# First attention of a two-layer decoder: the order and the start of the weight loads, and the order of the first products

## The chip, the cores and the metric

One program runs on the eight cores of one Trainium2 chip. Each core takes one of four sequences and every second row of it; all cores load all the weights. The metric is the device time of the slowest core, in microseconds (us). Nothing is exchanged between cores.

## The reference

Two layers of attention and feed-forward on a 256 x 256 input per sequence, each with a residual:

```python
x = x + L0_xattn(layernorm(x), ctx, ctx, mask, ...)  # 32 heads of 8, 8 key groups, causal, softmax
x = x + L0_ffn(layernorm(x), w1, w2, w3)             # ternary weights, activations rounded to 8 bits
x = x + L1_xattn(layernorm(x), ctx, ...)             # 16 heads of 128, rope, RMS norms
x = x + L1_ffn(layernorm(x), ...)                    # 8 experts, low-rank, two of them picked
```

L0_xattn makes `k = ctx @ w_k.T`, `v = ctx @ w_v.T`, `q = layernorm(x) @ w_q.T` and softmax attention over them. L0_ffn rounds its weights to -1, 0, 1 times `mean(|w|)`, so all of w1, w2, w3 has to be read once for the mean before it can be rounded.

## The kernel before, in words

The program is three blocks with a barrier of all engines between them: `first_attention`, `first_ffn`, and one block for the second layer. The change is inside `first_attention`. Every engine has its own list of instructions, written by hand in the order in which it runs them; semaphores order the engines against each other. The names in the profile: PE is TensorE (matmul), DVE VectorE, ACT ScalarE, POOL GpSimd, SP the queue that issues most loads.

- **Loads.** SP issues X, wk, wv, two masks and then, one behind the other, all the large weights: WVC, WKC, w12, w3 (in the profile both w12 and w3 are `raw`), WK, WV, WQ, small tables, WO, WA, WG. ACT issues CT (the context, transposed), wq, cols, wo, bo. POOL issues `tri` and `mask1`.
- **Warm-up.** `keep_warm` (L82) has PE multiply zeros; 9 such matmuls stand at PE's start.
- **First products.** PE makes the keys of the first layer (L521, wk x CT, once `wk0` says that wk *and* wv are in), turns the normalised x (L527), stacks the keys for groups 0 to 3 (L533, into two banks), makes the queries (L564) and the values (L568) and stacks the queries (L539). The stacking needs `kp`, the keys split into three bf16 parts by ACT (L357) and DVE (L427 to L431). DVE copies both banks of stacked keys to `Km` (L436), then splits the queries (L445 to L449). With that done, the loop over the 8 key groups starts (L581 first): maxima, their transposition, scores, exponentials.
- **POOL.** Besides building constants, POOL splits each weight of the later layers in place into two bf16 halves (L842, called from L338 and L343): first CTS from CT (L335, L337), then WVC, WKC, WK, WV, WQ, the rope tables, WO, WA, each when its load is in. The block ends for all engines only when POOL is through.
- **Ternary weights.** While the loop runs, ACT (L399) and DVE (L489) sum |w12| and |w3|. Behind its last maxima, DVE turns w12 and w3 into the rounded W12 and W3: nine `tensor_scalar` from on-chip memory (SBUF) to SBUF (L500, L503, L506), with a wait on itself behind the third and the sixth. After these, DVE finishes the second half of the attention (`attended(1)`, L475 and L476), which PE's last transposes (L675) and output product (L681) need.

Of the kernel before, what the change touches and what calls it, by code (L numbers as in the profile page):

```python
# [228 lines left out]
def first_attention(p):  # L229
# [13 lines left out]
    with ExitStack() as c:  # L243
# [21 lines left out]
        (s_x, s_ct, s_wk, s_wq, s_wo, s_m, s_cols, s_eng, s_zero, s_pick, s_var, s_sd, s_xn, s_dch, s_tr, s_xT, s_v, s_va, s_k, s_khi, s_kp, s_q, s_qhi, s_qp,  # L265
         s_valid, s_st, s_sk, s_kk, s_aq, s_cts, s_a, s_fa, s_nt, s_mr, s_s, s_e, s_pv, s_ot, s_t, s_ao, s_aoT, s_aot, s_y, s_xr, s_tern, s_abs, s_warm, s_tot) = \
            p.sems(c, "x0 ct0 wk0 wq0 wo0 m0 cols0 eng0 zero0 pick0 var0 sd0 xn0 dch0 tr0 xT0 v0 va0 k0 khi0 kp0 q0 qhi0 qp0 "
                      "valid0 st0 sk0 kk0 aq0 cts0 a0 fa0 nt0 mr0 s0 e0 pv0 ot0 t0 ao0 aoT0 aot0 y0 xr0 tern0 abs0 warm0 tot0")
        p.spent = range(s_x.num, s_tot.num + 1)

        with nc.Block() as block:  # L271
            @block.sync
            def _(sp):
                sp.dma_start(p.X[:, :, :], a["x"].rearrange("(t p) d -> p t d", p=P)).then_inc(s_x, 16)
                sp.dma_start(wk[:, :, :], a["wk0T"].rearrange("(k p) n -> p k n", p=P)).then_inc(s_wk, 16)
                sp.dma_start(wv[:, :, :], a["wv0T"].rearrange("(k p) n -> p k n", p=P)).then_inc(s_wk, 16)
                sp.dma_start(mask_i[:, :], a["mask_tok"]).then_inc(s_m, 16)
                sp.dma_start(mask_r[KR:KR + 1, :], a["mask_row"]).then_inc(s_m, 16)
                load_weights(p, sp, "WVC WKC")
                sp.dma_start(p.w12, a["w12T"].rearrange("(k p) n -> p k n", p=P)).then_inc(p.loaded["w12"], 16)  # L280
                sp.dma_start(p.w3, a["w3T"].rearrange("(k p) n -> p k n", p=P)).then_inc(p.loaded["w3"], 16)
                load_weights(p, sp, "WK WV WQ")
                sp.dma_start(p.ropeK[:, :, :], a["ropeK"]).then_inc(p.loaded["rope"], 16)
                sp.dma_start(p.ropeQ[:, :, :], a["ropeQ"]).then_inc(p.loaded["rope"], 16)
                sp.dma_start(p.qkw[:, :], a["qkw"]).then_inc(p.loaded["qkw"], 16)
                sp.dma_start(p.sel[:, :, :], a["sel"]).then_inc(p.loaded["sel"], 16)
                sp.dma_start(p.confT[:, :, :], a["confT"].rearrange("(k p) e -> p k e", p=P)).then_inc(p.loaded["conf"], 16)
                sp.dma_start(p.confb[:, :], a["confb"]).then_inc(p.loaded["conf"], 16)
                sp.dma_start(p.wealth[:, :], a["wealth"]).then_inc(p.loaded["conf"], 16)
                load_weights(p, sp, "WO WA WG")  # L290

            @block.gpsimd
            def _(g):
# [51 lines left out]
            @block.scalar  # L345
            def _(act):
                act.dma_start(CT[:, :, :], a["ctxT"].rearrange("(k p) n -> p k n", p=P)).then_inc(s_ct, 16)
                act.dma_start(wq[:, :, :], a["wq0T"].rearrange("(k p) n -> p k n", p=P)).then_inc(s_wq, 16)
                act.dma_start(cols[:, :], a["cols"]).then_inc(s_cols, 16)
                act.dma_start(wo[:, :, :], a["wo0T"].rearrange("(k p) n -> p k n", p=P)).then_inc(s_wo, 16)  # L350
                act.dma_start(bo[:, :], a["bo0"]).then_inc(s_wo, 16)
# [59 lines left out]
            def _(v):  # L411
# [21 lines left out]
                def keys(b):  # L433
                    v.wait_ge(s_sk, b + 1)
                    for e in range(2):
                        v.tensor_scalar(Km[:, e, 2 * b:2 * b + 2, :], bank[4 + b][0:ROWS, :].rearrange("p (g n) -> p g n", g=2),  # L436
                                        cols[:, e:e + 1], cols[:, 2 + e:3 + e], ALU.mult, ALU.add).then_inc(s_kk, 1)

                v.wait_ge(s_cols, 16)
                keys(0)  # L440
                keys(1)

                for h in range(2):
                    v.wait_ge(s_qhi, h + 1)
                    v.scalar_tensor_tensor(qr[:, h, :], bank[3 - h][:, 0:S], HD0 ** -0.5, qp[:, 0, h, :], ALU.mult, ALU.subtract).then_inc(s_qp, 1)  # L445
# [68 lines left out]
            @block.tensor  # L514
            def _(pe):
                pe.wait_ge(s_warm, 1)
                keep_warm(p, pe, bank[7][:, :], 9)
                pe.wait_ge(s_ct, 16)
                pe.wait_ge(s_wk, 32)
                for k in range(KD):  # L520
                    mm = pe.matmul(bank[1][0:KR, 0:S], wk[:, k, :], CT[:, k, :], start=(k == 0), stop=(k == KD - 1))  # L521
                mm.then_inc(s_k, 1)
# [22 lines left out]
                def stacks(step):  # L545
                    nonlocal jobs
                    for kind, i in JOBS[step]:
# [4 lines left out]
                        (stack_queries if kind == "q" else stack_keys)(i, bank[6 + jobs % 2], s_st)  # L552
                        jobs += 1

                pe.wait_ge(s_pick, 2 * len(TERMS0) + 1)
                pe.wait_ge(s_kp, 3)
                pe.wait_ge(s_valid, 4)
                for b in range(2):
                    stack_keys(b, bank[4 + b], s_sk)
# [6 lines left out]
                for t in range(TB):  # L566
                    for k in range(KD):
                        mm = pe.matmul(bank[0][:, t * KR:(t + 1) * KR], CT[:, k, t * P:(t + 1) * P], wv[:, k, :], start=(k == 0), stop=(k == KD - 1))  # L568
                mm.then_inc(s_v, 1)
                pe.wait_ge(s_qp, 3)  # L570
                stacks(0)
                pe.wait_ge(p.loaded["tri"], 16)
# [1221 lines left out]
```

## Time and profile before

| | |
|---|---|
| median of 3 runs | 207.63 us (207.59 to 208.06) |
| the profiled execution | 207.99 us |
| its span on the slowest core (6), first to last instruction | 206.2 us |
| spans of the 8 cores | 203.0 to 206.2 us |
| PE busy | 183.4 us (89%) |
| DVE busy | 139.4 us (68%) |
| ACT busy | 95.8 us (46%) |
| POOL busy | 94.6 us (46%) |
| loaded | 20.61 MB |

A span runs from a core's first to its last instruction; the execution's own time is 1.8 us longer than the slowest span. Times inside the trace count from the start of the core's span. A group of instructions that follow each other is one row in a timeline: its start, its length, engine, line, operation, what it writes and reads, and in brackets how long the engine had been idle and what ended that.

### The profile page before, as it was taken

Reading aid. Unit: us, or ns where it says so; the run is one execution under the profiler, and the core shown is the slowest. Engines: PE = TensorE matmul, PEld = TensorE weight load, DVE = VectorE, ACT = ScalarE, POOL = GpSimd, SP = SyncE. Lnnn points to the kernel's source line nnn. Section 1 sums busy time; section 2 is a strip of 40 time slices with the busy share of each in tenths; the row PEclk is TensorE's granted clock in tenths of the full one; section 3 lists DMA queues with packets and bytes.
Section 4 is the critical chain, followed back from the end, with each engine's and each line's share of the span. In section 5 each row is a group of like instructions: output and inputs, shape, how many; then the busy total and the mean of one; then the engine's idle time right before and its main releaser. Section 6 shows DMA issues by size and latency. Waiting matters only on the chain.

```text
span 206.2 us, 3895 instructions; the slowest of 8 cores (203.0 to 206.2 us)
## 1 busy us (share of the span) xinstructions
PE 183.4 (89%) x1521; PEld 133.0 (64%) x1521; DVE 139.4 (68%) x316; ACT 95.8 (46%) x197; POOL 94.6 (46%) x111
## 2 busy tenths in 40 slices
PE   7069889999799799969899988999999999999994
PEld 2038665764546474529785566677876997888872
DVE  6356589685597569855998657858465761856673
ACT  2010349985634563523438567564637464322320
POOL 8996338999200000034068999999990000000000
PEclk9855899999999999999999999999999999999999
DMA  5999999990000000019999200000000000000000
GB/s 152 228 307 337 316 271 332 312 298 34 2 3 0 0 0 0 3 51 279 295 307 343 80 0 0 3 0 0 3 2 0 3 3 0 3 0 2 3 0 25
DMA packets 11608, 20.61 MB, mean 100 GB/s; under 512 B 1732, under 2 KB 7494, under 8 KB 11334
## 3 DMA queue, kind: packets, MB, share of 16 engines
q1 hardware_dynamic: 10374, 19.48, 30.5%
q10 hardware_dynamic: 928, 0.79, 1.5%
q0 software_dynamic: 288, 0.10, 0.4%
q8 instruction: 12, 0.20, 0.4%
q14 instruction: 6, 0.05, 0.1%
HBM read 20.33 MB, written 0.13 MB: 99 GB/s over the span
## 4 chain that ended last, share of the span: by engine, by line
PE 38%; DVE 9%; ACT 7%; issue 2%; DVEq 0%
PE d L1664 9%; PE d L1679 4%; PE c L1283 3%; ACT E L1032 3%; PE c L1315 3%; PE c L1258 2%; PE d L1613 2%; DVE ropeT L1129 2%; PE d L1599 1%; PE c L1270 1%; PE d L85 1%; ACT ropeT L1040 1%; PE d L1673 1%; PE c L1237 1%; PE c L1302 1%
## 5 line engine op out<-in xcount | busy, mean ns | idle before, releaser
L842 POOL TENSOR_TENSOR kv_room<-kv_room 128x512 bf16<-128x512 f32 x6 | 6.5, 1118 | 30.5 <-DVE xn L109 20.4
L468 DVE TENSOR_REDUCE NM<-pair 128x2 bf16<-128x512 f32 (+1 forms) x24 | 15.8, 688 | 5.9 <-PE pair L583 3.8
L1664 PE MATMUL d<-zm,WB 128*128 128x256 bf16 x168 | 19.3, 273 | 0.0
L1664 PEld LDWEIGHTS d<-zm,WB 128*128 128x128 bf16 x168 | 16.3, 98 | 1.9
L1032 ACT ACTIVATE E<-c,bias,rq 128x512 f32<-128x512 f32 x16 | 12.3, 773 | 4.9 <-DVE bias L1120 4.9
L1129 DVE TENSOR_TENSOR ropeT<-c,ropeT 128x512 bf16<-128x512 f32 x16 | 10.7, 685 | 5.6 <-ACT ropeT L1040 5.6
L842 POOL TENSOR_TENSOR WB<-WB 128x448 bf16<-128x448 f32 x16 | 14.3, 937 | 0.0
L1040 ACT ACTIVATE ropeT<-c 128x512 bf16<-128x512 f32 x16 | 9.2, 598 | 9.4 <-PE c L1270 9.4
L1258 PE MATMUL c<-kv_room,QT 128*128 128x512 bf16 x48 | 13.0, 388 | 0.1
L85 PE MATMUL pair<-warm 128*128 128x512 bf16 x36 | 10.8, 443 | 1.3 <-POOL warm L294 1.3
L79 ACT ACT_TABLE_LOAD x8 | 10.3, 1283 | 3.4 <-issue 3.3
L1283 PE MATMUL c<-kv_room,ropeT 128*128 128x128 bf16 x144 | 10.1, 219 | 1.2 <-DVE ropeT L1129 1.2
L1283 PEld LDWEIGHTS c<-kv_room,ropeT 128*128 128x128 bf16 x144 | 8.9, 96 | 2.8 <-DVE ropeT L1129 1.8
L1115 DVE TENSOR_REDUCE nm<-c 128x1 f32<-128x512 f32 x16 | 10.5, 682 | 0.1
L1679 PE MATMUL d<-WQ,WDA 128*128 128x256 bf16 x84 | 10.3, 273 | 0.0
L1270 PE MATMUL c<-identf,E 128*128 128x128 f32 x64 | 9.1, 273 | 0.0
L393 ACT ACTIVATE kv_room<-pair 128x512 f32<-128x512 f32 x15 | 8.0, 619 | 2.5 <-PE pair L607 2.5
L1679 PEld LDWEIGHTS d<-WQ,WDA 128*128 128x128 bf16 x84 | 8.1, 98 | 1.3 <-DVE WQ L1556 0.2
L842 POOL TENSOR_TENSOR WQ<-WQ 128x4096 bf16<-128x4096 f32 x1 | 7.0, 7017 | 4.1 <-DMA WQ<-WQ_in 4.1
L481 DVE CAST Qt<-pair 2x512 bf16<-2x512 f32 x8 | 5.6, 697 | 3.9 <-PE pair L597 3.8
L372 ACT ACTIVATE Qt<-pair,cols 99x512 bf16<-99x512 f32 x8 | 5.6, 708 | 5.4 <-PE pair L539 5.4
L716 POOL MEMSET less<- 128x1 f32 x1 | 0.1, 103 | 17.3 <-POOLq L271 17.3
(310 smaller groups left out, 486.5 us busy)
## 6 DMA issues: line engine op xcount, KB each, us to landing
WB<-WB_in SPq DMA_DIRECT2D x1, 3584.0 KB, 16.3
WQ<-WQ_in SPq DMA_DIRECT2D x1, 2048.0 KB, 15.9
WO<-WO_in SPq DMA_DIRECT2D x1, 2048.0 KB, 19.8
WG<-WG_in SPq DMA_DIRECT2D x1, 1792.0 KB, 15.4
WDA<-WDA_in SPq DMA_DIRECT2D x1, 1792.0 KB, 25.3
raw<-w12T_in SPq DMA_DIRECT2D x1, 1408.0 KB, 14.3
WA<-WA_in SPq DMA_DIRECT2D x1, 1024.0 KB, 22.6
WD<-WD_in SPq DMA_DIRECT2D x1, 896.0 KB, 20.0
```

The lines of the kernel that those rows point to most:

```text
L85: pe.matmul(out, p.warm[:, 0:P], p.warm[:, :], start=True, stop=True)
L468: v.tensor_reduce(out, src, AX.X, ALU.max, negate=True).then_inc(s_fa, 1)
L842: return g.tensor_tensor(half(words, 1), words_f32(words), half(words, 0), ALU.subtract)
L1032: act.activation(E[:, u % 2, h, :], Sb(h)[:, :], ACT.Exp, bias=bias[:, u % 2, h:h + 1], scale=rq[:, 1, REP1 * u + h:REP1 * u + h + 1], acc ...
L1040: act.activation(PTs[:, i % 4, 0, :], turned(u, k)[:, :], ACT.Copy).then_inc(s_phi, 1)
L1115: ch.add(v.tensor_reduce(nm[:, u % 2, h:h + 1], Sb(h)[:, :], AX.X, ALU.max, negate=True))
L1129: v.tensor_tensor(PTs[:, i % 4, 1, :], turned(u, k)[:, :], PTs[:, i % 4, 0, :], ALU.subtract).then_inc(s_plo, 1)
L1258: pe.matmul(Sb(h)[:, :], half(QT[:, REP1 * u + h, :, :], x), half(p.KT[:, u, :, :], y), start=(i == 0), stop=False)
L1270: mm = pe.transpose(turned(u, k)[:, h * P:(h + 1) * P], E[:, u % 2, h, k * P:(k + 1) * P], p.identf[:, :])
L1283: mm = pe.matmul(bank[6][:, h * P:(h + 1) * P], PTs[:, i % 4, x, h * P:(h + 1) * P], half(p.V[:, k, u * HD1:(u + 1) * HD1, :], y), start=( ...
L1664: mm = pe.matmul(lora(m, w), half(p.WB[:, w, t, m * P:(m + 1) * P, :], x), zm[:, y, w, t, :], start=(i == 0), stop=(i == 3 * ET1 - 1))
L1679: mm = pe.matmul(ranks(t), half(p.WDA[:, m, t * P:(t + 1) * P, :], x), HW[:, y, m, :], start=(m == 0 and i == 0), stop=(m == MT1 - 1 and i ...
```

## The change

- SP now issues X, wq, the two masks, and then **waits for wk** before it issues anything else. The first large loads are w3 and w12; WVC, WKC, WK and WV follow, then wo and bo (before on ACT's queue), WQ and the rest as before.
- ACT issues CT, **wk**, cols, **wv**. wv has a semaphore of its own, and PE's first product waits for wk and CT only.
- PE warms up with **15** matmuls, makes the values right behind the transposes, stacks the keys of groups 0 and 1, makes the queries, then stacks the keys of groups 2 and 3. The waits on the copied keys and on the values are moved into the loop.
- The copy of the second bank of stacked keys to `Km` goes from DVE to ACT, ahead of ACT's copies of the stacked queries.
- POOL **waits until DVE has split both halves of the queries** (`s_qp`, 6) before it makes CTS; all its splits of weights stand behind this.

SP's list, its first rows before the change (a DMA row names what it fills):

```order
L274 DMA X<-x_in 128x2x256
L275 DMA wk<-wk0T_in 128x2x64
L276 DMA wv<-wv0T_in 128x2x64
L277 DMA mask_i<-mask_tok_in 128x2
L278 DMA mask_r<-mask_row_in 1x256
L181 DMA WVC<-WVC_in 128x2x512
L181 DMA WKC<-WKC_in 128x2x512
L280 DMA raw<-w12T_in 128x2x1408
L281 DMA raw<-w3T_in 128x6x256
L181 DMA WK<-WK_in 128x2x512
L181 DMA WV<-WV_in 128x2x512
L181 DMA WQ<-WQ_in 128x2x2048
```

and after it:

```order
L276 DMA mask_r<-mask_row_in 1x256
L277 DMA mask_i<-mask_tok_in 128x2
L279 DMA raw<-w3T_in 128x6x256 [waits wk0]
L280 DMA raw<-w12T_in 128x2x1408
L181 DMA WVC<-WVC_in 128x2x512
L181 DMA WKC<-WKC_in 128x2x512
L181 DMA WK<-WK_in 128x2x512
L181 DMA WV<-WV_in 128x2x512
L283 DMA wo<-wo0T_in 128x2x256
L284 DMA bo<-bo_in 1x256
L181 DMA WQ<-WQ_in 128x2x2048
```

Everything from w3 on stands behind a wait; the same bytes stand ahead of WQ in either order, with wo's among them.

PE's list, from its second row to the stacked queries, before:

```order
L85 MATMUL pair<-warm 128x512 x8
L521 MATMUL pair<-CT,wk 64x256 [waits wk0,ct0]
L527 MATMUL pair<-identf,xn 128x128 [waits xn0,eng0]
L533 MATMUL pair<-kp,pick_words 99x256 [waits valid0,kp0,pick0]
L533 MATMUL pair<-kp,pick_words 99x256 x11
L564 MATMUL pair<-xT,wq 128x256 [waits xT0,wq0]
L568 MATMUL pair<-wv,CT 128x64 x4
L539 MATMUL pair<-qp,pick_words 99x256 [waits qp0]
```

and after:

```order
L85 MATMUL pair<-warm 128x512 x14
L526 MATMUL pair<-CT,wk 64x256 [waits wk0,ct0]
L532 MATMUL pair<-identf,xn 128x128 [waits xn0,eng0]
L563 MATMUL pair<-wv,CT 128x64 [waits wv0]
L538 MATMUL pair<-kp,pick_words 99x256 [waits valid0,kp0,pick0]
L538 MATMUL pair<-kp,pick_words 99x256 x5
L573 MATMUL pair<-xT,wq 128x256 [waits xT0,wq0]
L538 MATMUL pair<-kp,pick_words 99x256 x6
L544 MATMUL pair<-qp,pick_words 99x256 [waits qp0]
```

The values moved ahead of the stacked keys, and half of the stacked keys behind the queries. The diff, without what these rows show:

```diff
@@ sync
+                sp.wait_ge(s_wk, 16)
+                sp.dma_start(p.w3, a["w3T"].rearrange("(k p) n -> p k n", p=P)).then_inc(p.loaded["w3"], 16)
+                sp.dma_start(p.w12, a["w12T"].rearrange("(k p) n -> p k n", p=P)).then_inc(p.loaded["w12"], 16)
                 load_weights(p, sp, "WVC WKC")
...
@@ gpsimd
                 g.wait_ge(s_ct, 16)
+                g.wait_ge(s_qp, 6)
                 g.tensor_copy(p.CTS[:, 0, :, :], CT[:, :, :]).then_inc(s_cts, 1)
@@ scalar
                 act.wait_ge(s_cols, 16)
+                act.wait_ge(s_sk, 2)
+                for e in range(2):
+                    act.activation(Km[:, e, 2:4, :], bank[5][0:ROWS, :].rearrange("p (g n) -> p g n", g=2), ACT.Identity,
+                                   scale=cols[:, e:e + 1], bias=cols[:, 2 + e:3 + e]).then_inc(s_ka, 1)
@@ vector
                 keys(0)
-                keys(1)
@@ tensor
-                keep_warm(p, pe, bank[7][:, :], 9)
+                keep_warm(p, pe, bank[7][:, :], 15)
                 pe.wait_ge(s_ct, 16)
-                pe.wait_ge(s_wk, 32)
+                pe.wait_ge(s_wk, 16)
...
-                pe.wait_ge(s_kk, 2 * 2)
-                pe.wait_ge(s_va, 1)
                 for s in range(G0 + 2):
+                    if s == 0:
+                        pe.wait_ge(s_kk, 2)
+                        pe.wait_ge(s_ka, 2)
+                    if s == 2:
+                        pe.wait_ge(s_va, 1)
```

## Rows read from the trace of the kernel before

**Rows 1.** Spans and granted clock of two of the cores.

```profile
core 5: 204.5 us, clock 1.000
core 6: 206.2 us, clock 0.967
```

**Rows 2.** Timeline of PE on core 6, up to the loop's first matmul.

```profile
1.30 4.02 PE L85 MATMUL pair<-warm 128*128 128x512 bf16 x9 [1.30 <-POOL warm L294]
10.33 1.94 PE L521 MATMUL pair<-CT,wk 128*64 128x256 f32 x4 [5.00 <-DMA wv<-wv0T_in]
...
15.23 2.77 PE L533 MATMUL pair<-kp,pick_words 65*99 65x256 bf16 x12 [1.92 <-issue]
17.79 3.62 PE L564 MATMUL pair<-xT,wq 128*128 128x256 f32 x8
...
24.50 0.38 PE L581 MATMUL pair<-tri,identb 128*128 128x512 bf16 x1 [0.28 <-ACT Qt L372]
```

**Rows 3.** Timeline of PE on core 2.

```profile
15.47 1.89 PE L564 MATMUL pair<-xT,wq 128*128 128x256 f32 x8
...
21.23 0.38 PE L581 MATMUL pair<-tri,identb 128*128 128x512 bf16 x1 [0.28 <-ACT Qt L372]
```

**Rows 4.** One window of core 6: busy time of each engine, PE's granted clock, DMA.

```profile
8.00:10.30 2.30, 0.00 (x0) 0.00 (x1) 0.00 (x0) 0.00 (x0) 2.30 (x7) 0.72 1.00 287
```

**Rows 5.** Timeline of DVE on core 6 before the loop.

```profile
5.95 1.37 DVE L109 TENSOR_SCALAR xn<-X,ln_mv,ln_rs 128x256 f32<-128x256 f32 x2
10.39 0.29 DVE L423 TENSOR_SCALAR kp<-mask_r 1x256 bf16<-1x256 int32 x1 [3.07 <-DMA mask_r<-mask_row_in]
...
13.80 1.33 DVE L431 TENSOR_TENSOR kp<-kr,kp 64x256 bf16<-64x256 f32 x1
16.83 2.97 DVE L436 TENSOR_SCALAR Km<-pair,cols 99x512 bf16<-99x512 f32 x4 [1.70 <-PE pair L533]
...
20.62 0.29 DVE L447 CAST qp<-qr 128x256 bf16<-128x256 f32 x1
```

**Rows 6.** SP's queue on core 6: start and length of one issue.

```profile
1.22 0.45 SPq L275 DMA_DIRECT2D wk<-wk0T_in  x1
```

**Rows 7.** DMA issues of core 6: size, us from issue to landing.

```profile
raw<-w12T_in SPq DMA_DIRECT2D x1, 1408.0 KB, 14.3
...
wk<-wk0T_in SPq DMA_DIRECT2D x1, 64.0 KB, 4.5
```

**Rows 8.** Timeline of DVE and of POOL on core 3.

```profile
17.42 1.55 DVE L447 CAST qp<-qr 128x256 bf16<-128x256 f32 x1
...
16.93 1.89 POOL L842 TENSOR_TENSOR WKC<-WKC 128x1024 bf16<-128x1024 f32 x1
```

**Rows 9.** Timeline of POOL on core 6.

```profile
14.82 2.07 POOL L842 TENSOR_TENSOR WVC<-WVC 128x1024 bf16<-128x1024 f32 x1
...
31.93 7.02 POOL L842 TENSOR_TENSOR WQ<-WQ 128x4096 bf16<-128x4096 f32 x1 [4.10 <-DMA WQ<-WQ_in]
...
42.47 7.01 POOL L842 TENSOR_TENSOR WO<-WO 128x4096 bf16<-128x4096 f32 x1
49.44 3.59 POOL L842 TENSOR_TENSOR WA<-WA 128x2048 bf16<-128x2048 f32 x1
```

**Rows 10.** Timeline of POOL and of DVE on core 5.

```profile
33.11 7.02 POOL L842 TENSOR_TENSOR WQ<-WQ 128x4096 bf16<-128x4096 f32 x1 [3.94 <-DMA WQ<-WQ_in]
...
50.62 3.59 POOL L842 TENSOR_TENSOR WA<-WA 128x2048 bf16<-128x2048 f32 x1
...
56.17 2.75 DVE L500 TENSOR_SCALAR raw<-raw,inv 128x1408 f32<-128x1408 f32 x3
```

**Rows 11.** Timeline of DVE on core 6, the ternary weights and behind.

```profile
57.97 2.75 DVE L500 TENSOR_SCALAR raw<-raw,inv 128x1408 f32<-128x1408 f32 x3
...
64.69 0.25 DVE L475 RECIPROCAL rinv<-pair 128x16 f32<-128x16 f32 x1
```

**Rows 12.** Timeline of PE on core 6, the end of the attention.

```profile
64.38 1.47 PE L870 MATMUL pair<-CTS,WKC 128*128 128x256 bf16 x12
65.81 0.66 PE L675 MATMUL pair<-identf,xn 128*128 128x128 f32 x4
...
67.16 1.99 PE L681 MATMUL pair<-wo,wq 128*128 128x256 f32 x8
```

More of the change, by code:

```diff
@@ L264, in first_attention @@
         bank = [p.pair[i // 2][:, i % 2 * 512:(i % 2 + 1) * 512] for i in range(8)]
[L265 to L268, printed above, removed]
+        (s_x, s_ct, s_wk, s_wv, s_wq, s_wo, s_m, s_cols, s_eng, s_zero, s_pick, s_var, s_sd, s_xn, s_dch, s_tr, s_xT, s_v, s_va, s_k, s_khi, s_kp, s_q, s_qhi, s_qp,
+         s_valid, s_st, s_sk, s_kk, s_ka, s_aq, s_cts, s_a, s_fa, s_nt, s_mr, s_s, s_e, s_pv, s_ot, s_t, s_ao, s_aoT, s_aot, s_y, s_xr, s_tern, s_abs, s_warm, s_tot) = \
+            p.sems(c, "x0 ct0 wk0 wv0 wq0 wo0 m0 cols0 eng0 zero0 pick0 var0 sd0 xn0 dch0 tr0 xT0 v0 va0 k0 khi0 kp0 q0 qhi0 qp0 "
+                      "valid0 st0 sk0 kk0 ka0 aq0 cts0 a0 fa0 nt0 mr0 s0 e0 pv0 ot0 t0 ao0 aoT0 aot0 y0 xr0 tern0 abs0 warm0 tot0")
         p.spent = range(s_x.num, s_tot.num + 1)
@@ L274, in _ @@
                 sp.dma_start(p.X[:, :, :], a["x"].rearrange("(t p) d -> p t d", p=P)).then_inc(s_x, 16)
-                sp.dma_start(wk[:, :, :], a["wk0T"].rearrange("(k p) n -> p k n", p=P)).then_inc(s_wk, 16)
-                sp.dma_start(wv[:, :, :], a["wv0T"].rearrange("(k p) n -> p k n", p=P)).then_inc(s_wk, 16)
+                sp.dma_start(wq[:, :, :], a["wq0T"].rearrange("(k p) n -> p k n", p=P)).then_inc(s_wq, 16)
+                sp.dma_start(mask_r[KR:KR + 1, :], a["mask_row"]).then_inc(s_m, 16)
                 sp.dma_start(mask_i[:, :], a["mask_tok"]).then_inc(s_m, 16)
-                sp.dma_start(mask_r[KR:KR + 1, :], a["mask_row"]).then_inc(s_m, 16)
+                sp.wait_ge(s_wk, 16)
+                sp.dma_start(p.w3, a["w3T"].rearrange("(k p) n -> p k n", p=P)).then_inc(p.loaded["w3"], 16)
+                sp.dma_start(p.w12, a["w12T"].rearrange("(k p) n -> p k n", p=P)).then_inc(p.loaded["w12"], 16)
                 load_weights(p, sp, "WVC WKC")
-                sp.dma_start(p.w12, a["w12T"].rearrange("(k p) n -> p k n", p=P)).then_inc(p.loaded["w12"], 16)
-                sp.dma_start(p.w3, a["w3T"].rearrange("(k p) n -> p k n", p=P)).then_inc(p.loaded["w3"], 16)
-                load_weights(p, sp, "WK WV WQ")
+                load_weights(p, sp, "WK WV")
+                sp.dma_start(wo[:, :, :], a["wo0T"].rearrange("(k p) n -> p k n", p=P)).then_inc(s_wo, 16)
+                sp.dma_start(bo[:, :], a["bo0"]).then_inc(s_wo, 16)
+                load_weights(p, sp, "WQ")
                 sp.dma_start(p.ropeK[:, :, :], a["ropeK"]).then_inc(p.loaded["rope"], 16)
@@ L347, in _ @@
                 act.dma_start(CT[:, :, :], a["ctxT"].rearrange("(k p) n -> p k n", p=P)).then_inc(s_ct, 16)
[L348 removed]
+                act.dma_start(wk[:, :, :], a["wk0T"].rearrange("(k p) n -> p k n", p=P)).then_inc(s_wk, 16)
                 act.dma_start(cols[:, :], a["cols"]).then_inc(s_cols, 16)
[L350 to L351 removed]
+                act.dma_start(wv[:, :, :], a["wv0T"].rearrange("(k p) n -> p k n", p=P)).then_inc(s_wv, 16)
                 act.wait_ge(s_eng, 3)
@@ L553, in stacks @@
                         jobs += 1
+                pe.wait_ge(s_wv, 16)
+                for t in range(TB):
+                    for k in range(KD):
+                        mm = pe.matmul(bank[0][:, t * KR:(t + 1) * KR], CT[:, k, t * P:(t + 1) * P], wv[:, k, :], start=(k == 0), stop=(k == KD - 1))
+                mm.then_inc(s_v, 1)
                 pe.wait_ge(s_pick, 2 * len(TERMS0) + 1)
@@ L557, in _ @@
                 pe.wait_ge(s_valid, 4)
-                for b in range(2):
-                    stack_keys(b, bank[4 + b], s_sk)
+                stack_keys(0, bank[4], s_sk)
                 pe.wait_ge(s_wq, 16)
@@ L565, in _ @@
                     mm.then_inc(s_q, 1)
[L566 to L569, printed above, removed]
+                stack_keys(1, bank[5], s_sk)
                 pe.wait_ge(s_qp, 3)
```

## The prediction

> **What bounds the kernel now.** I read the spans of the cores first, then each engine's timeline up to the end of the attention, then the one place where POOL and DVE use the same memory. The slowest core is 6 with 206.2 us [rows 1], and the reader is to see that the cores differ in when they start the loop over the key groups: core 6 at 24.50 [rows 2], core 2 at 21.23 [rows 3]. What happens before that is a chain: PE ends its 9 warm-up matmuls at 5.3, waits 5.00 us until wv is in, and starts the key product at 10.33 [rows 2]. The idle time also costs the clock: the mean granted clock of 8.0 to 10.3 is 0.72 [rows 4], which is 1.3 us of the 2.3 at the half level (1.2 GHz), so it fell at about 9.0, 3.7 us after PE's last work. At that level L564 takes 3.62 us; on core 2, at the full level, 1.89 [rows 2, 3].
>
> From the loop on, core 6 has a fixed rhythm: 33.47 us from its first matmul to DVE's first ternary instruction L500 (24.50 to 57.97), then 6.72 us of nine ternary instructions until DVE is free for L475 [rows 2, 11]. PE is then already through with what doesn't need DVE: L870 ends at 65.85, 7.9 us behind L500's start, and L675 follows at once [rows 12]. DVE is as late as PE there, so a delay of the ternary work is a delay of the kernel. From L500's start to the end it is 148.2 us on core 6 (206.2 - 57.97) and 148.3 on core 5 (204.5 - 56.17) [rows 1, 10, 11].
>
> **The front gets shorter.** wk landed at 1.22 + 4.5 = 5.7 [rows 6, 7]; the new place, second on ACT's queue, is about the same. The 15 warm-up matmuls end between 6.6 and 8.0 (six more, at 0.22 or 0.45 us each by 4.02 / 9 [rows 2]). I take 6.6, so the key product starts 3.7 us earlier, and the pause of 5 us is gone, and with it the half clock. Behind it, at the full level, L521 and L564 lose half of 1.94 and 3.62 (1.0 and 1.7 [rows 2, 3]); of L533's 2.77, half the matmuls move behind the queries and the rest go at double speed (2.0); two of L436's four copies go to ACT (1.5 of 2.97, the ACT copies running beside the split of the queries); L431, 1.33 us where its neighbours of similar size take 0.3 to 0.4 (CAST L447: 0.29), loses 0.9 [rows 5]. That is 3.7 + 7.1 = 10.8, less 0.9 for the values now ahead of the keys and the waits that open between: the loop starts 9.9 us earlier on core 6, at 14.6. The masks held DVE until 10.39 [rows 5]; they stand one issue earlier now and without a large load behind. If they still come at 9, the loop starts at 16.3. Cores whose X comes late would start at 16 to 16.5. Range 14.5 to 18.
>
> w12 and w3, 2.2 MB, are issued at about 5.8 and go first. ACT wants w12 some 3 us into the loop, at 17.8. At the 287 GB/s of [rows 4] they take 7.6 us, from 7 to 14.6; before, w12 landed 14.3 us after its issue with WVC and WKC ahead [rows 7], 20.1 if that held again. I take the nearer, 15 to 17.5: hidden.
>
> **What POOL does does not get shorter.** POOL's chain hangs on WQ's landing: split of WQ from 31.93, tables, WO from 42.47, WA until 49.44 + 3.59 = 53.03, 21.1 us in all [rows 9]; on core 5, the latest shown, 33.11 to 54.21 [rows 10]. The new wait of POOL on the split queries ends near 15, ahead of the landing of WVC, and delays nothing. WQ itself cannot come earlier: the same bytes stand ahead of it, and SP issues none of the large ones until 5.7. What is allowed to move before is X, CT, wq, wk, wv and tri, 0.93 MB or 3.2 us at 287 GB/s [rows 4]. Bounds of the delay: 0 and 3 us; I take 0.7, as the queues hold data for most of the wait.
>
> **The two now meet.** Before, POOL was through at 53.03 and the ternary work began at 57.97. After, DVE gets to L500 at 14.6 + 33.47 = 48.1 on core 6 (49.9 on a core that starts at 16.4), while POOL is in WO and then WA until 53.7. Do they disturb each other? CAST L447, SBUF to SBUF like L500, takes 0.29 us alone [rows 5] and 1.55 on core 3, where it starts inside POOL's split of WKC (16.93 to 18.82) and ends at 18.97, just behind it [rows 8]. So DVE stood for the whole of POOL's instruction. The other way round, POOL's WVC takes 2.07 where the equal WKC takes 1.89 [rows 8, 9], beginning when the L431 that had waited for its forerunner was let in [rows 5]. L500 runs 1408 elements in 0.92 us, 1.5 per ns, while L109 and L447 show what such instructions do beside POOL; I take all nine as exclusive against POOL's splits. The maxima in the loop ran beside WQ's 7 us split in the fixed rhythm above, so they are not hurt.
>
> The Trainium skill, page SBUF — State Buffer, section Who interferes with whom, says that VectorE and GpSimd share a pair of ports under an exclusive lock for a whole instruction, and that cast and tensor_scalar can ask for it while tensor_reduce never does on trn2. By that rule the sum below stands; without it the time would be that of the third rival.
>
> So L500 waits for WO's end, and WA's split comes in behind WO or at one of DVE's two waits on itself, 3.59 us wherever it falls. WO's rest, WA and the ternary work run one after the other on one port, and DVE is free as if L500 had started at WA's end. This no longer depends on the front, as long as the loop starts before 53.7 - 33.5 = 20.
>
> Core 5 is then the last: 54.21 + 0.7 + 0.1 for handing over = 55.0; + 148.3 = 203.3.
>
> **A second cost: PE's clock.** On core 5 PE would be through with L870 at 15.4 + 33.5 + 7.9 = 56.8, and DVE with `attended(1)` at 55.0 + 6.7 + 1.1 = 62.8: 6 us idle where the trace has none [rows 12]. An idle stretch of 5.0 us cost the clock at the front [rows 2, 4]. L675 and L681 then start at the half level: at most 0.5 + 1.7 = 2.2 us more (0.66 and 1.99 [rows 12], the second the shape of L564: 1.89 against 3.62), at least the 0.5. At the front the first warm-up matmuls ran 4.02 us before the rest sped up, and L681 begins 1.35 behind L675 in [rows 12], so half to all of it is slow: 1.6.
>
> The Trainium skill, page TensorE: Matmul & The Clock Gate, Part 1, says likewise that TensorE falls to 1.2 GHz when left idle and returns only after work; a kernel in which it doesn't is my second case.
>
> Sum: 203.3 + 1.6 = 204.9 of span; the execution's time is 207.99 - 206.2 = 1.8 more: **206.7 us**. The median of the runs, 207.63, is 0.36 below the profiled one, which I leave to the range: 0.9 us or 0.45% faster.
>
> **Rivals.**
> 1. *Port-bound, clock lost for a while* (the forecast): 206.7, own range 205.4 to 208.1 (delay of WQ 0 to 1.5, clock 0.5 to 2.2). Chance 0.55.
> 2. *Port-bound, but the clock stays or returns at once*, for instance because PE's idle stretch is shorter, the loop starting at 18: 206.7 - 1.6 = 205.1. For: the masks may be late. Against: even then the stretch is 3.3 us, near the 3.7 after which it fell. Chance 0.12.
> 3. *DVE keeps the port through all nine instructions*, or is not kept out: L500 waits only for WO, 51.3 on core 5, and the span is 51.3 + 148.3 = 199.6, 201.4 us; without any contention 198 to 200. For: L431 was let in at the first change of instruction on core 6. Against: DVE empties twice in the nine, and WA stands ready. Chance 0.16.
> 4. *Slower: the clock doesn't come back before the feed-forward.* Decides if it is still low some 5 us after L675 starts. Then L681 is slow to its end (0.6 more), and the context products that open the next block, L870 among them (1.47 [rows 12]), take double; the two lines and four warm matmuls are 1.3 + 1.5 + 0.9 = 3.7 us of PE there, of which half to all counts: 209 to 211. For: at the front the half level lasted from 9.0 until past the end of L564 at 21.4. Against: that stretch had pauses and small matmuls. A delay of WQ by 3 us would also end here, at 209. Chance 0.12.
> 5. *The front does not get shorter*: wk or the masks come as late as before, the held weights then late too; 207.6. Against: nothing large is left beside them. Chance 0.05.
>
> **The numbers.** A measurement tells this kernel from an unchanged one at about 0.3%, 0.6 us: below 207.0 is faster, above 208.25 slower. Faster: 0.62 of case 1 (0.34), cases 2 and 3 (0.28): 0.62. Slower: case 4 and a tenth of case 1 and 5: 0.14. The rest, 0.24, is same. Range: 201.5, where half of case 3 is in, to 208.6, which leaves out half of case 3 and most of case 4.
>
> **What would show it.** The loop's first matmul at 14.5 to 18 on every core, L521's successor at the full level. WQ's split beginning at 32 to 34.5. L500's group (three) 5 us or more instead of 2.75, or a long one in L503's. WA's split beginning late if DVE was let in first. L675 preceded by 3.5 to 6 us idle, a granted clock of 0.5 there, L681 at 2.5 to 3.6. Wrong would be: L500 at its 2.75 beside WO's split; WQ landing over 2 us later; a wait of ACT for w12; or a later stage of different length, of which the rows say nothing.

## The result and the profile after

| | before | after |
|---|---|---|
| median | 207.61 us (207.49 to 208.06, 4 runs) | 209.57 us (208.76 to 211.74, 4 runs) |
| ratio, 95% interval | 1 | 1.0111 (1.0073 to 1.0148) |
| the profiled execution | 207.99 us | 208.76 us |

The change makes the kernel 1.1% slower, where 206.7 us was forecast. Some executions of every kernel are disturbed, with a lower granted clock on some cores and a longer time: the medians are over all executions, the ratios over the undisturbed ones, of which one kernel in experiment 8 has just two. The line numbers in the rows below are each kernel's own. First the spans of the changed kernel, which answer to [rows 1]:

```profile
core 0: 207.0 us, clock 0.984
core 1: 199.8 us, clock 0.991
core 2: 205.7 us, clock 0.983
core 3: 200.1 us, clock 1.000
```

Cores 4 to 7 have 202.8, 205.8, 202.9 and 205.7. Before, all lay within 203.0 to 206.2. Now one core of each pair of neighbours is 2.8 to 7.2 us behind the other. The question is what the late four have in common.

PE on core 6 (first three rows) against [rows 2], then the loop's first matmul on core 0:

```profile
6.51 1.05 PE L526 MATMUL pair<-CT,wk 128*64 128x256 f32 x4 [0.42 <-DMA wk<-wk0T_in]
...
10.08 1.89 PE L573 MATMUL pair<-xT,wq 128*128 128x256 f32 x8
...
14.90 0.38 PE L587 MATMUL pair<-tri,identb 128*128 128x512 bf16 x1 [0.33 <-ACT Qt L379]
```

```profile
16.47 0.38 PE L587 MATMUL pair<-tri,identb 128*128 128x512 bf16 x1 [0.33 <-ACT Qt L379]
```

The front is 9.6 us shorter on core 6, at the full clock (1.89 for eight matmuls, not 3.62). The spread is not made there: the loop starts at 14.9 to 17.1 everywhere, and core 3, which starts it at 16.37, 0.1 us before core 0, ends 6.9 us before it. It is made by the loads. SP's queue on core 0 (first row) and core 1: start and length of the issue that the wait for wk holds back.

```profile
7.45 0.37 SPq L279 DMA_DIRECT2D raw<-w3T_in  x1
```

```profile
6.33 0.37 SPq L279 DMA_DIRECT2D raw<-w3T_in  x1
```

Windows of core 0, then of core 1: the last three columns are the granted clock, the busy share of the DMA engines and GB/s.

```profile
6.00:8.00 2.00, 0.55 (x3) 0.33 (x3) 1.56 (x7) 0.30 (x1) 2.00 (x8) 1.00 0.45 85
8.00:10.00 2.00, 2.00 (x15) 1.50 (x13) 1.67 (x5) 0.97 (x2) 2.00 (x6) 1.00 0.00 0
10.00:12.00 2.00, 1.06 (x9) 1.02 (x9) 0.92 (x3) 0.00 (x0) 1.85 (x7) 1.00 0.73 225
```

```profile
6.00:8.00 2.00, 2.00 (x12) 1.03 (x11) 1.94 (x4) 0.38 (x1) 2.00 (x8) 1.00 0.29 67
8.00:10.00 2.00, 1.57 (x16) 1.46 (x15) 1.25 (x4) 0.60 (x1) 2.00 (x6) 1.00 0.92 299
10.00:12.00 2.00, 2.00 (x13) 1.73 (x11) 1.65 (x3) 0.39 (x1) 1.85 (x8) 1.00 1.06 429
```

Core 0 issues w3 1.1 us after core 1 and then moves 0 GB/s for two more microseconds while its neighbour moves 299 and then 429. With 241 and 335 in the next two microseconds core 1 is ahead by about 1.2 MB at 14 us; between 20 and 40 us both move alike (321 and 314 GB/s). At that rate 1.2 MB are 3.7 us, and WQ comes 6.0 us apart; what makes the other 2.3 us is not shown. POOL shows what comes of it, core 0 and then core 1, against [rows 9, 10]:

```profile
36.04 7.02 POOL L851 TENSOR_TENSOR WQ<-WQ 128x4096 bf16<-128x4096 f32 x1 [4.83 <-DMA WQ<-WQ_in]
46.58 7.01 POOL L851 TENSOR_TENSOR WO<-WO 128x4096 bf16<-128x4096 f32 x1
53.55 3.59 POOL L851 TENSOR_TENSOR WA<-WA 128x2048 bf16<-128x2048 f32 x1
```

```profile
30.05 7.02 POOL L851 TENSOR_TENSOR WQ<-WQ 128x4096 bf16<-128x4096 f32 x1 [4.79 <-DMA WQ<-WQ_in]
...
48.17 3.60 POOL L851 TENSOR_TENSOR WA<-WA 128x2048 bf16<-128x2048 f32 x1
```

WQ's split starts at 34.7 to 36.0 on cores 0, 2, 5, 7 and at 30.1 to 31.3 on the others. The other executions have no trace, but their spans show one late core in each pair too, not always the same (200.0 and 206.2, 205.8 and 200.6, 201.8 and 205.6, 209.9 and 201.7). The Trainium skill, page HBM Reference, section Specifications (TRN2), says that two neighbouring cores share one memory's bandwidth and that one alone gets well above its share. The trace agrees in kind: core 1 moved 383 to 394 GB/s from 9 to 10 us, while core 0 moved nothing, and each about 320 later with both at work.

DVE on core 0, where the port decides, against [rows 11]:

```profile
49.53 4.08 DVE L501 TENSOR_SCALAR mean<-mean 128x3 f32<-128x3 f32 x1
53.65 0.18 DVE L502 RECIPROCAL inv<-mean 128x3 f32<-128x3 f32 x1
53.86 5.83 DVE L505 TENSOR_SCALAR raw<-raw,inv 128x1408 f32<-128x1408 f32 x3
```

An instruction of three elements per partition lasts until WO's split ends (53.59), and the first ternary group takes 5.83 in place of 2.75, since WA's split has come in. PE on core 0 then, against [rows 12]:

```profile
56.36 1.47 PE L879 MATMUL pair<-CTS,WKC 128*128 128x256 bf16 x12
64.79 1.11 PE L684 MATMUL pair<-identf,xn 128*128 128x128 f32 x4 [6.96 <-DVE xn L481]
...
66.98 2.91 PE L690 MATMUL pair<-wo,wq 128*128 128x256 f32 x8
71.15 1.51 PE L866 MATMUL pair<-WVC,CTS 128*128 128x512 bf16 x6 [1.26 <-PEq L271]
72.50 1.47 PE L879 MATMUL pair<-CTS,WKC 128*128 128x256 bf16 x12
```

6.96 us idle, then 1.11 and 2.91 in place of 0.66 and 1.99: the clock's price is 1.4 us. The granted clock is 0.50 from 64.5 to 69.0 and 0.98 in the microsecond behind.

### The profile page after: what moved, and what is told of

It reads as the page before. It is cut to its first block, busy times and chain, and to the rows that moved or that the text cites. A ratio compares the mean times of both kernels' runs of the same rounds, so it can differ in the third digit from the quotient of the medians.

```text
span 207.0 us, 3898 instructions; the slowest of 8 cores (199.8 to 207.0 us)
## 1 busy us (share of the span) xinstructions
PE 180.1 (87%) x1517; PEld 131.3 (63%) x1527; DVE 143.9 (70%) x314; ACT 97.2 (47%) x199; POOL 94.8 (46%) x111
## 4 chain that ended last, share of the span: by engine, by line
PE 38%; DVE 9%; ACT 7%; issue 2%; DVEq 0%
PE d L1673 9%; PE d L1688 4%; PE c L1292 3%; ACT E L1041 3%; PE c L1324 3%; PE d L1622 2%; PE c L1267 2%; DVE ropeT L1138 2%; PE d L1608 1%; PE c L1279 1%; ACT ropeT L1049 1%; PE d L85 1%; PE d L1682 1%; PE c L1246 1%; PE c L1311 1%
## 5 line engine op out<-in xcount | busy, mean ns | idle before, releaser
L1673 PEld LDWEIGHTS d<-zm,WB 128*128 128x128 bf16 x168 | 16.3, 98 | 1.9
L85 PE MATMUL pair<-warm 128*128 128x512 bf16 x39 | 11.4, 435 | 1.8 <-POOL warm L297 1.3
L1267 PE MATMUL c<-kv_room,QT 128*128 128x512 bf16 x44 | 12.1, 387 | 0.4
L85 PEld LDWEIGHTS pair<-warm 128*128 128x128 bf16 x42 | 4.4, 112 | 6.9 <-issue 3.1
L1480 ACT ACTIVATE WQ<-hw 128x256 bf16<-128x256 f32 x7 | 2.9, 417 | 10.2 <-DVE hw L1561 10.2
## 6 DMA issues: line engine op xcount, KB each, us to landing
WG<-WG_in SPq DMA_DIRECT2D x1, 1792.0 KB, 14.6
WD<-WD_in SPq DMA_DIRECT2D x1, 896.0 KB, 18.8
```

The source lines that it names most:

```text
L85: pe.matmul(out, p.warm[:, 0:P], p.warm[:, :], start=True, stop=True)
L1267: pe.matmul(Sb(h)[:, :], half(QT[:, REP1 * u + h, :, :], x), half(p.KT[:, u, :, :], y), start=(i == 0), stop=False)
L1673: mm = pe.matmul(lora(m, w), half(p.WB[:, w, t, m * P:(m + 1) * P, :], x), zm[:, y, w, t, :], start=(i == 0), stop=(i == 3 * ET1 - 1))
```

## The experiments

Each ratio is to the kernel before on the same chip.

**1. No wait of SP.** The changed kernel with one line less.

```diff
-                sp.wait_ge(s_wk, 16)
```

> The changed kernel with SP's wait for wk taken out; every order stays. Theory: the wait makes one core of each neighbouring pair (0 and 1, 2 and 3, 4 and 5, 6 and 7) start its large loads 1.0 to 1.9 us before the other; in the trace of the changed kernel the later one then moves nothing for 2 us or more and lands WQ 3.6 to 6 us behind its neighbour (POOL's split from 36.04 on core 0, 30.05 on core 1). Without the wait the pairs start together again and WQ's split begins at 30.5 to 33.5 on all eight cores, as before the change. The loop starts a little later (15 to 17.5 in place of 14.9 to 16.5), which stays hidden, and the time is 205.5 to 207.0. Rival A: WQ is late because wo stands ahead of it and w3, w12 first; then the split still begins at 34 or later on four cores and the time stays at 208.5 to 210. Rival B: without the wait wk itself comes late (behind w3 and w12) and the loop starts at 19 or later; the time is then 206.5 to 208.

Measured 207.11 us, ratio 0.9984 (0.9950 to 1.0017). WQ's split begins at 30.9 to 33.4; on cores 0 and 1:

```profile
33.38 7.02 POOL L850 TENSOR_TENSOR WQ<-WQ 128x4096 bf16<-128x4096 f32 x1 [5.82 <-DMA WQ<-WQ_in]
```

```profile
32.33 7.02 POOL L850 TENSOR_TENSOR WQ<-WQ 128x4096 bf16<-128x4096 f32 x1 [4.37 <-DMA WQ<-WQ_in]
```

The pairs are level to within 1.1 us, the time 0.1 us above the expected range. The order of the loads, which stayed, is not the cause: rival A falls. The time also lies in rival B's range, but the loop started at 17.1 to 18.8, later than expected and earlier than rival B's 19, and still short of the 20 up to which, by the prediction, the start doesn't count.

**2. The wait, ending at one time on all cores.**

```diff
                 sp.wait_ge(s_wk, 16)
+                sp.wait_ge(s_pick, 13)
```

> The changed kernel, with SP waiting for wk and, besides, for POOL's thirteenth pick (the end of L321 in the changed kernel, 8.2 to 8.4 us on every core and later than any core's wk). So all cores issue w3 within 0.3 us of each other, at 8.4. Theory: what unbalances a pair is the difference of 1.0 to 1.9 us in the time of issue; with an even start WQ's split begins within 1.5 us on the two cores of each pair, at 32.5 to 35 on all, and the time is 207.0 to 208.5 (the even case pays 1 to 2 us of empty queues on the cores that led). Rival: one core of a pair is served ahead whenever both ask at once from an empty start; then four cores still land WQ 3 us or more behind the other four and the time stays at 209 to 210.5.

Measured 210.31 us, 1.0124 (1.0078 to 1.0169). w3 is issued at 8.38 to 8.57, and the pairs are within 1.9 us of each other (35.50 and 35.58 on cores 0 and 1), so the difference of issue is what parts them. But all of them are late, at 34.1 to 36.2, as late as the late four of the changed kernel: the price of queues that had run empty was underestimated, and the time came out in the rival's range without the rival's four late cores. From 8 to 10 us cores 0 and 1 moved 13 and 23 GB/s; the first bytes of all cores came 0.8 to 1.3 us behind the issue, against 1.8 to 2.9 us on the late cores of the changed kernel, whose neighbours were already loading.

**3. The old kernel with the wait.**

```diff
+                sp.wait_ge(s_wk, 32)
                 load_weights(p, sp, "WVC WKC")
```

> The kernel before with one line more: SP waits for wk and wv before WVC, the first large load; all orders stay as they were. Theory: the wait alone unbalances the pairs: the two cores of a pair issue WVC 0.5 us or more apart, and one lands WQ 3 us or more behind the other (POOL's split 30.5 to 32 against 34 to 37). The loop starts earlier than before (17 to 21 in place of 21 to 24.5), so the ternary work, at 51 to 54.5, meets POOL's WA, which ends at 52 to 57. Time 206.5 to 209.5. Rival: the imbalance belongs to the new order (w3 and w12 first, wo on SP's queue); then WQ's split begins at 31 to 34 on all eight cores, and the time is 204.5 to 206.5.

Measured 207.56 us, 1.0008 (0.9982 to 1.0035). Cores 0 and 1 part by 3.7 us (34.85 and 31.13), cores 2 and 3 not at all (33.56, 33.54), the others by 1.4 and 1.7, where 3 us or more in every pair were expected. The loop starts at 19.9 to 22.0, 1.3 to 2.5 us earlier than before (21.2 to 24.5), but on cores 0, 2 and 3 the ternary work now begins just 0.3 us behind WA's end: there, what the front gives, the late WQ takes. On the slowest core of this trace, 5, it doesn't: the ternary work starts at 57.36, 1.2 us behind WA's end, and DVE had waited 1.1 us for w3.

**4. Bytes under way during the wait.**

```diff
+                load_weights(p, sp, "WVC WKC")
                 sp.wait_ge(s_wk, 16)
                 sp.dma_start(p.w3, ...)
...
-                load_weights(p, sp, "WVC WKC")
```

> The changed kernel with WVC and WKC (0.5 MB each) issued ahead of SP's wait for wk; w3, w12 and the rest stay behind it. Theory: the wait costs because the queues run empty from about 7 us until 1 to 2.6 us behind the next issue; with 1 MB under way they don't, so the two cores of a pair stay level, WQ's split begins at 31 to 33.5 on all eight, and the time is 206.0 to 207.5 (POOL's WA still meets the ternary work). wk may land 0.5 to 1.5 us later, which stays hidden. Rival: the imbalance comes from the wait itself, whatever is under way; four cores at 34 or later, 208.5 to 210.

Measured 206.07 us, 0.9940 (0.9915 to 0.9965). WQ's split begins at 31.1 to 34.1. The wait is the same and w3 is issued at times just as different (6.5 to 8.9), 1.6 us apart on cores 0 and 1, whose splits of WQ are 0.5 apart: what costs is that the queues run dry. The price is at the front, where wv and the masks come late and the loop starts at 17.2 to 21.2.

**5. PE kept warm ahead of its wait for the second half of the attention.**

```diff
+                keep_warm(p, pe, bank[2][:, :], 16)
                 pe.wait_ge(s_ao, 2 * TB)
```

> The changed kernel with 16 warm-up matmuls (3.5 us at the full clock) of PE ahead of its wait for the second half of the attention, in which it was idle for 3.9 to 7.0 us on six cores. Theory of the clock: with the idle stretch cut to under 3.5 us the clock stays full, L684 takes 0.66 and L690 1.99 on all cores in place of up to 1.11 and 3.51; 0.5 to 1.9 us less on the slow cores, time 207.8 to 209.0. Rival: DVE's lateness alone decides and the clock is no term: time unchanged, 209.2 to 209.9.

Measured 208.34 us, 1.0048 (1.0018 to 1.0079), 1.2 us less than the changed kernel. PE on core 5 of this run:

```profile
64.03 0.66 PE L685 MATMUL pair<-identf,xn 128*128 128x128 f32 x4 [2.38 <-DVE xn L481]
...
65.37 1.99 PE L691 MATMUL pair<-wo,wq 128*128 128x256 f32 x8
```

The time is in the expected range, but the reason given for it is shown only in part. Core 5 kept the clock. The other three cores on which WQ was late didn't, although PE was idle for only 2.5 to 3.0 us before L685: core 7 needed 3.68 for L691, cores 1 and 2 1.11 and 1.12 for L685 and 2.27 and 2.38 for L691. So idle time under 3.5 us did cost the clock, and the 1.2 us are a difference of two medians taken on two chips, of which the rows show a part as the clock's.

**6. POOL's splits moved off the ternary work.** Three places for both splits were tried in the changed kernel (a fourth, for WA alone, is experiment 8), the first this one:

```diff
@@ first block
-                split_weights(p, g, "WO WA")
+                g.wait_ge(s_tern, 12)
+                split_weights(p, g, "WO")
@@ feed-forward's block
+                g.wait_ge(s_q, TB)
+                split_weights(p, g, "WA")
```

> The changed kernel with POOL's splits of WO and WA moved behind DVE's nine ternary instructions: WO waits for the ninth of them, WA stands in the feed-forward's block behind DVE's L757 (line of the kernel before: the rounding of q). Theory: the ternary work was delayed by the shared port alone, so its first group (L505) takes 2.75 us on every core and starts as soon as the loop is through, at 48 to 50.5, also on the cores where WQ is late; L684 follows PE's own work at once, at the full clock. Slowest span 199.5 to 202, time 201.3 to 203.8. Rival A: something else on the late cores (a load that comes late, not POOL) holds the ternary work or PE; time 205 to 209. Rival B: WO's split of 7 us, now at 55 to 62, holds DVE's work behind it or the block's end; time 204 to 207.

Measured 205.23 us, 0.9906 (0.9877 to 0.9935). L505 takes 2.75 on all cores and starts at 48.4 to 50.3, although WQ is 2.6 us or more behind the neighbour's on four of them. But WO's split ends at 64.23 on core 1 and holds the block's end (rival B), and WA's holds DVE again: `sa<-qs,mean`, two instructions, 3.72 in place of 0.36.

The second place has both splits in the feed-forward's block:

> The changed kernel with the same move: WO behind the rounding of q, WA behind the rounding of h, both in the feed-forward's block. With the splits behind the ternary work (205.2 us) WO's split of 7.02 us ended at 62.3 to 64.2, after PE's last product of the block (L690, ended by 61.1 on most cores), and PE's first matmuls of the next block came 2 to 3 us later than they could, on five cores at the half clock. Theory: with WO out of that block the block ends 1.2 us behind L690 and the next starts at 62.3 at the full clock; 2 to 3.3 us less, 202.0 to 203.3. Rival: DVE's instructions in the feed-forward are held by the splits (WO takes 7 us from 67.5, the rounding of h begins at 74.5); 203.5 to 206.

Measured 207.57 us, 1.0002 (0.9983 to 1.0022): worse than the first place by 2.3 us, and worse than the rival's range. The rival named the right kind of loss and not the size. DVE and POOL on core 1:

```profile
67.48 7.14 DVE L763 TENSOR_SCALAR sa<-qs,mean 128x2 f32<-128x2 f32 x2
```

```profile
67.46 7.02 POOL L854 TENSOR_TENSOR WO<-WO 128x4096 bf16<-128x4096 f32 x1 [3.55 <-DVE q L760]
```

The third has WO begin behind these two instructions:

> The changed kernel with POOL's splits of WO and WA in the feed-forward's block, WO now behind `sa` (DVE's two instructions of 128x2 elements behind the rounding of q) and WA behind the rounding of h. In the run with WO one step earlier these two, 0.36 us in other runs, took 7.14 us: the split of 7.02 had begun beside them. Theory: the lock hit only them; the large ones behind read PSUM or are not of the kind that waits, but for the rounding of h, 0.3 us at most. So 5.5 to 6 us less than 207.57: 201.5 to 202.5, which is the port's and the clock's price taken out of the change. Rival: other instructions of DVE are held in their place, the hqT of L763 first; 203.5 to 207.

Measured 207.19 us, 0.9958 (0.9930 to 0.9985): the rival's case, with another instruction than it named. PE waits for that one and, on seven of the eight cores, pays with the clock as well (2.50 to 3.75 us for L919; 1.96 on core 0). DVE, POOL, then PE on core 1:

```profile
68.66 0.19 DVE L910 RECIPROCAL krms<-krms 128x8 f32<-128x8 f32 x1
68.89 5.58 DVE L912 TENSOR_TENSOR kv_room<-identf,krms 128x1024 f32<-128x1024 f32 x1
```

```profile
66.37 7.02 POOL L854 TENSOR_TENSOR WO<-WO 128x4096 bf16<-128x4096 f32 x1 [4.02 <-DVE sa L763]
```

```profile
74.61 3.75 PE L919 MATMUL pair<-kv_room,ones 128*128 128x512 f32 x4 [3.50 <-DVE kv_room L912]
```

The reciprocal, from SBUF too, was not held; the product of two SBUF tensors was. The Trainium skill, page SBUF — State Buffer, section Who interferes with whom, says that a DVE instruction with two SBUF inputs contends with a GpSimd instruction that reads SBUF. The 5.58 us in place of 1.23 agree.

In the kernel before, the second and third place were tried as controls:

> The kernel before with POOL's splits of WO and WA moved into the feed-forward's block: WO behind DVE's rounding of q, WA behind its rounding of h. Theory: in the kernel before POOL is through with WA at 53 to 54.2 and the ternary work begins at 56 to 58, so nothing meets and nothing is gained: 207.2 to 208.2, no difference. Rival A: POOL disturbs the loop itself and its absence shows: 205 to 207. Rival B: in the new place the splits hold DVE in the feed-forward: 208.5 to 210.

> The kernel before with the same move of the two splits. Theory: nothing met in the kernel before, so nothing is gained: 207.0 to 208.2. The 214 us of its sibling with WO behind the rounding of q was the one held instruction (7 us). Rival: POOL's work disturbs the loop as such; 205 to 206.5.

Measured 214.08 us, 1.0286 (1.0239 to 1.0333), and 213.07 us, 1.0263 (1.0227 to 1.0299). Both expectations fell, the first beyond even its rival B: there was nothing to gain, and the same two instructions are held in the traces (`sa` 7.14 us, L903 5.58), against a loss of 6.5 and 5.5 us.

**7. The same places without SP's wait.** The first and the third:

> Both edits at once: no wait of SP for wk, and POOL's splits of WO and WA behind the ternary work. Theory: with the splits moved, WQ's landing is off the path, so taking the wait out gives nothing more; the loop starts up to 1 us later on the slower cores. Time within 1 us of the kernel with the splits moved alone, 201.3 to 204.5. Rival: the pair's imbalance also costs later stages (WO, WG, WB); then this one is 1 to 2 us faster than that.

> The same without SP's wait for wk. Theory: the wait is worth the front: without it wk comes late on some cores (PE waited up to 2.5 us for it, the loop began at 16.4 to 21.2, against 14.9 to 16.8 with the wait), and with the port free that is a delay of the end. The slowest core 1.5 to 3.5 us later than with the wait: 203 to 205.5. Rival: the wait's gain and its unbalanced loads cancel; within 0.5 us of the kernel with the wait.

Measured 208.60 us, 1.0039 (1.0005 to 1.0074), and 209.79 us, 1.0104 (1.0075 to 1.0133): 3.4 and 2.6 us more than with the wait. The first expectation fell. The second had the delay right (1.5 to 3.5 us later than with the wait) and the time wrong, as its partner took 207.19 us and not 201.5 to 202.5. PE on core 0 of the first shows why:

```profile
11.90 1.97 PE L563 MATMUL pair<-wv,CT 128*128 128x64 f32 x8 [3.01 <-DMA wv<-wv0T_in]
...
14.94 3.28 PE L573 MATMUL pair<-xT,wq 128*128 128x256 f32 x8
...
21.15 0.38 PE L587 MATMUL pair<-tri,identb 128*128 128x512 bf16 x1 [0.96 <-ACT Qt L379]
```

wv is late, the clock falls, the loop starts at up to 21.15 (22.75 in the second). With POOL out of the way that front is on the path, and there the wait does pay.

**8. WA alone behind the ternary work, with three orders of loading.**

```diff
-                split_weights(p, g, "WO WA")
+                split_weights(p, g, "WO")
+                g.wait_ge(s_tern, 12)
+                split_weights(p, g, "WA")
```

> The changed kernel with WA alone moved behind the ternary work, once more beside a usable run of the kernel before (six executions so far: 204.26 to 206.32). Theory: 204.3 to 206.0, so the move gives back some 4 us of the changed kernel's 209.57, and 1 to 2 us of WQ's lateness stay, since one core of each pair still begins WO at 44.6 to 46.2. Rival: 207 or more.

Measured 205.54 us, 0.9889 (0.9825 to 0.9954). With the loads of experiment 4 as well:

> The same move of WA in the kernel with WVC and WKC issued ahead of the wait (206.07 us). Theory: level loads end WO's split at 48.2 to 51.7, the loop is through at 50.7 to 54.7, so the ternary work hardly waits; the end is set by the start of the loop (17.2 to 21.2) alone. Less than the kernel it is made from by 1.5 to 3 us: 203.2 to 204.6. Rival: the late starts of the loop (wv and the masks behind the large loads) eat it; 205 to 206.

Two executions count, 204.58 and 205.30 us, too few for a ratio: WO's end is early, but the loop starts at 16.3 to 19.6, the rival's case in part. So the small loads were put first and one weight left ahead (lines in brackets stand for loads that the diff moves or passes by):

```diff
@@ sync
+                (masks)
                 sp.dma_start(wq ...)
-                (masks)
+                load_weights(p, sp, "WVC")
                 sp.wait_ge(s_wk, 16)
                 (w3, w12)
-                load_weights(p, sp, "WVC WKC")
-                load_weights(p, sp, "WK WV")
+                load_weights(p, sp, "WKC WK WV")
@@ scalar
                 (CT, wk)
+                (wv)
                 (cols)
-                (wv)
```

> The kernel with WVC alone ahead of the wait, the masks and wv early, and WA behind the ternary work, once more, beside a usable run of the kernel before (its one such execution so far took 202.98 us, its cores 198.1 to 201.2). Theory: level loads and a short front hold at once; 202.5 to 204.0, faster than before by 1.7 to 2.4%. Rival: that execution was a lucky one, and in others a pair parts as before; 204.5 to 206.

Measured **202.80 us, 0.9755 (0.9700 to 0.9811)**: faster than both kernels. WQ's splits are 0.9 to 2.3 us apart within a pair, and the loop starts at 14.9 to 17.3. The slowest core is 3, at 201.2 us; its POOL, then DVE, then PE:

```profile
33.49 7.02 POOL L853 TENSOR_TENSOR WQ<-WQ 128x4096 bf16<-128x4096 f32 x1 [5.27 <-DMA WQ<-WQ_in]
...
44.03 7.01 POOL L853 TENSOR_TENSOR WO<-WO 128x4096 bf16<-128x4096 f32 x1
58.20 3.60 POOL L853 TENSOR_TENSOR WA<-WA 128x2048 bf16<-128x2048 f32 x1 [7.16 <-DVE W L513]
```

```profile
51.31 2.75 DVE L507 TENSOR_SCALAR raw<-raw,inv 128x1408 f32<-128x1408 f32 x3
```

```profile
59.16 0.66 PE L686 MATMUL pair<-identf,xn 128*128 128x128 f32 x4 [0.53 <-DVE xn L483]
...
60.51 1.99 PE L692 MATMUL pair<-wo,wq 128*128 128x256 f32 x8
```

Last, these loads with WA back behind WO:

> The first kernel of the three with WA back in its place behind WO: the loads level and early, WA ahead of the ternary work. Theory: WA's end sets the ternary work again, WQ's split at 31.5 to 34.8 plus 21 us is 52.5 to 55.9, so this is the case of the forecast (WQ late by 0 to 1.5 us): 206.0 to 207.5, 3 us or more above the first. Rival: with the loads level WA costs little, within 1.5 us of the first.

Measured 206.62 us, 0.9954 (0.9923 to 0.9984). DVE and PE on its slowest core, 3:

```profile
50.78 5.83 DVE L505 TENSOR_SCALAR raw<-raw,inv 128x1408 f32<-128x1408 f32 x3
```

```profile
61.71 1.12 PE L684 MATMUL pair<-identf,xn 128*128 128x128 f32 x4 [4.88 <-DVE xn L481]
...
63.90 3.04 PE L690 MATMUL pair<-wo,wq 128*128 128x256 f32 x8
```

So WA's place is worth 3.8 us with level loads (206.62 against 202.80) and 4.0 with parted ones (209.57 against 205.54), and the new loads 2.7 to 3.0 us with either place of WA. (The 209.57 was taken on another chip than the other three; the kernel before took 207.61 and 207.75 on the two.) The new loads differ in more than the weight ahead of the wait, namely in the place of masks and wv; as the loop starts no earlier than in the changed kernel (14.9 to 17.1), the gain is put down to WQ, which now comes by 33.5 instead of 36.0.

## Why the prediction was wrong, point by point

- **The front.** Right: 14.90 on core 6 where 14.6 was forecast, 14.9 to 17.1 on all, at the full clock. One of the signs of being wrong did occur: ACT waited 0.8, 0.8 and 0.3 us for w12 on cores 0, 2 and 5, where it landed at up to 20.5 and not at 15 to 17.5. It cost nothing: on core 0 DVE was at the scaling of `mean` 33.1 us behind the loop's start, in the old rhythm.
- **The delay of WQ. This step failed.** "I take 0.7, as the queues hold data for most of the wait", with 0 and 3 as bounds. Against the kernel before, WQ's split came 1.6 to 4.9 us later on four cores (36.04 on core 0, 31.12 before) and 0.6 to 2.1 earlier on the other four; the latest of all cores went from 33.11 to 36.04, 2.9 us. Three things were missing. First, wk took 4.8 to 6.7 us to land, not 4.5, so that SP went on at 6.1 to 8.0 (7.1 to 8.0 on the late four) and not at 5.8. Second, the queues did not hold data: on core 0 they moved 23 GB/s from 7.0 to 7.5 and nothing from 8 to 10. Third, a core's loads are not its own: one that issued 1.0 to 1.9 us after its neighbour waited 1.8 to 2.9 us for its first bytes. Experiment 2 tells the second from the third: with both cores of a pair starting together, at 8.4 to 8.6, WQ's latest split is at 36.2, from an issue 0.4 to 1.5 us later than on the late four here, so a late issue into empty queues makes the slowest core as late without a neighbour's lead; the neighbour decides which core pays, and the other one is spared. With the latest split at 33.4 and 32.9 (experiments 1 and 8), inside the bounds, the kernels take 207.11 and 206.62 us, and the forecast was 206.7. The prediction did name 3 us of delay as ending at 209, but inside a rival of 0.12, and it named WQ over 2 us later as what would make it wrong.
- **The meeting of POOL and DVE.** Right: 5.83 us in the first ternary group on seven cores, the eighth let in only at WA's end (51.88). The prediction spoke of the nine ternary instructions only: the scaling of `mean`, of three elements, waited too, 4.08 us.
- **The clock.** Right in kind, and 1.4 us on core 0 where 1.6 was taken. One reading behind the 1.6 was wrong: the 4.02 us after which "the rest sped up" are all nine warm-up matmuls, with no faster one behind them [rows 2]. The clock was back before the next block, whose first matmuls took 1.51 and 1.47, so the mechanism of rival 4 did not occur, though its time did.
- **The sum.** The rule used, a core's WQ split plus 21.1, plus 148.3 and the clock, gives 36.04 - 33.11 = 2.9 us instead of 0.7, or 208.9 in place of 206.7; the profiled execution took 208.76. The median, 209.57, is 0.8 us higher; the other executions have late cores of up to 209.9 us of span, and no trace shows by what. The chance of "slower" was also added wrongly: 0.12 and a tenth of 0.55 and of 0.05 are 0.18, not 0.14.

What stays open is why wk lands up to 1.9 us apart on two neighbouring cores, and why a core whose queues had run dry waits 1.8 to 2.9 us for its first bytes beside a busy neighbour, and 0.8 to 1.3 us beside one that starts with it; the runs show that it does.

## What to carry to other kernels

Holding back large loads behind a small one is cheap only as long as something is under way: leave one transfer ahead of the wait, and put the small loads ahead of that. Before a front is shortened, ask what the freed engine runs into; here most of the gain appeared only after one 3.6 us instruction of POOL was moved, and two other places for POOL's work gained little or nothing, as they held DVE again. And where two cores share a memory, look at the time by pairs: on cores 0 and 1 a difference of one microsecond in the time of issue became six by the time WQ landed.

## What the runs showed of the hardware

- A core with empty queues that issued its loads 1.1 us after its neighbour moved 0 GB/s from 8 to 10 us while the neighbour moved 299; in the kernel before, with both under way, cores 0 and 1 moved 309 and 278 in that stretch.
- Of DVE's instructions beside a split of POOL, a TENSOR_SCALAR with SBUF on both sides waited for its whole length even with 128x2 elements (7.14 in place of 0.36) or 128x3 (4.08); a TENSOR_TENSOR of two SBUF inputs waited (5.58 in place of 1.23). A RECIPROCAL from SBUF to SBUF (0.19 us, and 0.18 for L502 inside WA's split) did not.
